# Experts of a mixture layer: the weight product and its application, taken expert by expert

## The edit

The units of the product and of the application now stand in one list, `EXPERTS`: 64 product units of expert e, and after the first three of them the 16 application units of expert e - 1; those of expert 7 come last. The weights come in 64 chunks of 512 hidden rows in a ring of three, and a unit of the product has 8 matmuls. The last addition of VectorE writes the finished weight into one SBUF tile `weT`, where the application reads it; the store to DRAM, the buffers `wev` and the load back are gone. The calculation of the gates on VectorE is cut into steps, each placed behind one addition of the first expert, and the transposes and the logits of that expert are moved between other units.

```diff
+def expert_order():
+    seq = []
+    for e in range(8):
+        for v in range(64):
+            if e >= 1 and v == 3:
+                seq += [("a", e - 1, tt) for tt in range(NT)]
+            seq.append(("p", e, v))
+    return seq + [("a", 7, tt) for tt in range(NT)]
...
-        win = [P.sb_at("win%d" % i, [128, 8, 1024], BF16, CH + i * 32 * KB) for i in range(2)]
-        wout = [P.sb_at("wout%d" % i, [128, 8, 1024], BF16, CH + i * 32 * KB + 16 * KB)
-                for i in range(2)]
+        win = [P.sb_at("win%d" % i, [128, 4, 1024], BF16, CH + i * 16 * KB) for i in range(3)]
+        wout = [P.sb_at("wout%d" % i, [128, 4, 1024], BF16, CH + i * 16 * KB + 8 * KB)
+                for i in range(3)]
+        weT = P.sb_at("weT", [128, 8, 1024], BF16, CH + 48 * KB)
         wacc = P.sb_at("wacc", [128, 8, 1024], F32, WACC)
-        wev = P.sb_at("wev", [128, 3, 1024], BF16, WEV)
-        weT = P.sb_at("weTs", [128, 4, 8, 1024], BF16, CH)
...
+        def pe_experts(pe):
             pe.wait_ge(o_res, NT)
...
+            for n, (kind, e, v) in enumerate(EXPERTS):
+                if kind == "a":
+                    if v == 0:
+                        pe.wait_ge(p_dve, (e + 1) * 56)
+                    pe.wait_ge(*evacuated(n - 3))
+                    for nh in range(2):
+                        for a in range(ND):
+                            ins = pe.matmul(acc[n % 3][:, nh * 512:(nh + 1) * 512],
+                                            lnT[:, a, v * 128:(v + 1) * 128],
+                                            weT[:, a, nh * 512:(nh + 1) * 512],
+                                            start=(a == 0), stop=(a == ND - 1))
+                    ins.then_inc(a_mm, 1)
...
+                c, dt = e * 8 + v // 8, v % 8
+                if dt == 0:
+                    pe.wait_ge(ch_ld[c % 3], 32 * (c // 3 + 1))
+                if e == 0 and v in (2, 4, 6, 8, 10):
+                    pe_transpose_ln(pe, 1, NT - 6 + v // 2, ln_tm1)
+                if e == 0 and v == 14:
+                    pe_logits(pe)
+                if n >= 3:
+                    pe.wait_ge(*evacuated(n - 3))
+                for a in range(4):
+                    for nh in range(2):
+                        ins = pe.matmul(acc[n % 3][:, nh * 512:(nh + 1) * 512],
+                                        win[c % 3][:, a, dt * 128:(dt + 1) * 128],
+                                        wout[c % 3][:, a, nh * 512:(nh + 1) * 512],
+                                        start=(a == 0), stop=(a == 3))
+                ins.then_inc(p_mm, 1)
...
+        def dve_experts(dve):
...
+                k, dt = divmod(v, 8)
+                dve.wait_ge(p_mm, e * 64 + v + 1)
+                if k == 1:
+                    dve.wait_ge(p_act, e * 8 + dt + 1)
+                else:
+                    dve.wait_ge(p_dve, e * 56 + (k - 2) * 8 + dt + 1)
+                if k < 7:
+                    dst = wacc[:, dt, :]
+                else:
+                    dst = weT[:, dt, :]
+                    if e >= 1 and dt == 0:
+                        dve.wait_ge(a_mm, e * NT)
+                dve.tensor_tensor(dst, acc[n % 3][:, :], wacc[:, dt, :],
+                                  ALU.add).then_inc(p_dve, 1)
+                if e == 0 and v >= 16:
+                    dve_gates(dve, v - 16)
...
-            for w in range(64):
-                e, dt = divmod(w, 8)
-                sp.wait_ge(p_dve, e * 24 + 16 + dt + 1)
-                sp.dma_start(out=weT_dram[e, :, dt, :], in_=wev[:, w % 3, :]
-                             ).then_inc(we_st[w % 3], 16)
...
-            for e in range(2, 8):
-                if e >= 4:
-                    sp.wait_ge(a_mm, (e - 3) * NT)
-                sp.dma_start(out=weT[:, e % 4], in_=weT_dram[e]).then_inc(we_ld[e % 4], 16)
...
+            for c in range(64):
+                e, k = divmod(c, 8)
                 if c == 0:
                     pool.wait_ge(dec_dve, DVE_TAB)
-                elif c == 1:
+                elif c == 2:
                     pool.wait_ge(o_mm, NT)
-                else:
-                    pool.wait_ge(p_mm, (c - 1) * 8)
...
+                elif c >= 3:
+                    pool.wait_ge(p_mm, (c - 2) * 8)
+                pool.dma_start(out=win[c % 3][:],
+                               in_=W["w_in"][e, k * 512:(k + 1) * 512, :]
+                               .rearrange("(p a) d -> p a d", p=128)).then_inc(ch_ld[c % 3], 16)
```

More of the change, by code:

```diff
@@ L362 @@
 RING, TBANK = unit_counts()
+def expert_order():
[6 more added lines that the diff above has]
+    return seq + [("a", 7, tt) for tt in range(NT)]
+EXPERTS = expert_order()
 def attention_steps():
@@ L423, in build_program @@
         W[name] = nc.dram_tensor(name, shape, F32, kind="ExternalInput").ap()
-    weT_dram = nc.dram_tensor("weT", [8, 128, 8, 1024], BF16, kind="Internal").ap()
     den_dram = nc.dram_tensor("den", [32, 2, 512], F32, kind="Internal").ap()
@@ L544, in build_program @@
         xr_ld = [sem("xr_ld%d" % i) for i in range(4)]
-        ch_ld = [sem("ch_ld%d" % i) for i in range(2)]
-        we_st = [sem("we_st%d" % i) for i in range(3)]
-        we_ld = [sem("we_ld%d" % i) for i in range(4)]
+        ch_ld = [sem("ch_ld%d" % i) for i in range(3)]
         l_st = [sem("l_st%d" % i) for i in range(4)]
@@ L562, in build_program @@
         p_mm, p_act, p_dve = sem("p_mm"), sem("p_act"), sem("p_dve")
-        lg_mm, g_dd, g_q, g_set = sem("lg_mm"), sem("g_dd"), sem("g_q"), sem("g_set")
+        lg_mm, g_dd, g_q = sem("lg_mm"), sem("g_dd"), sem("g_q")
         a_mm, a_ev = sem("a_mm"), sem("a_ev")
@@ L1062, in dve_layer0 @@
             dve_normalise(dve, 1, 7, lambda i: xres[:, i, :], ln_tm1)
[L1066 to L1073, removed]
-            pe.wait_ge(o_res, NT)
[L1075 to L1111, removed]
+        def evacuated(n):
+            kind, e, v = EXPERTS[n]
+            if kind == "a":
+                return a_ev, e * NT + v + 1
+            if v < 8:
+                return p_act, e * 8 + v + 1
+            return p_dve, e * 56 + v - 7
@@ new lines, in pe_experts @@
+        def pe_experts(pe):
+            pe.wait_ge(o_res, NT)
+            for n, (kind, e, v) in enumerate(EXPERTS):
+                if kind == "a":
+                    if v == 0:
[8 more added lines that the diff above has]
+                    ins.then_inc(a_mm, 1)
+                    if e == 7 and v >= 5:
+                        pe_transpose_ln(pe, 2, v - 5, ln_tm2)
+                    continue
+                c, dt = e * 8 + v // 8, v % 8
[14 more added lines that the diff above has]
+                ins.then_inc(p_mm, 1)
+            for i in range(NT - 5, NT):
+                pe_transpose_ln(pe, 2, i, ln_tm2)
@@ new lines, in pe_logits, with act_experts @@
+        def pe_logits(pe):
+            pe.wait_ge(l_te[1], NT)
+            for tt in range(NT):
+                for a in range(ND):
+                    ins = pe.matmul(pS[:, tt * 8:(tt + 1) * 8],
+                                    lnT[:, a, tt * 128:(tt + 1) * 128], wgT[:, a, :],
+                                    start=(a == 0), stop=(a == ND - 1))
+            ins.then_inc(lg_mm, 1)
+        def act_experts(act):
+            for n, (kind, e, v) in enumerate(EXPERTS):
+                if kind == "p" and v < 8:
+                    act.wait_ge(p_mm, e * 64 + v + 1)
@@ L1112, in act_product @@
                     if e >= 1:
-                        act.wait_ge(p_dve, (e - 1) * 24 + 16 + dt + 1)
-                    act.activation(wacc[:, dt, :], acc[v % 3][:, :],
+                        act.wait_ge(p_dve, (e - 1) * 56 + 48 + v + 1)
+                    act.activation(wacc[:, v, :], acc[n % 3][:, :],
                                    AF.Identity).then_inc(p_act, 1)
-        def dve_gates(dve):
+                if kind == "p" and e == 0 and v in (2, 4, 6, 8, 10):
+                    act_evac_ln(act, 1, NT - 6 + v // 2)
@@ L1118, in dve_gates @@
+                if kind == "p" and e == 0 and v == 32:
+                    act.wait_ge(g_dd, 1)
+                    act.activation(mo_gs[:, 3, :], mo_gs[:, 2, :], AF.Exp).then_inc(g_q, 1)
+        def dve_gates(dve, step):
             m1n, m2n, dd, qq, invd, glo = (mo_gs[:, i, :] for i in range(6))
             lg = mo_lg
-            dve.wait_ge(lg_mm, 1)
-            dve.tensor_copy(lg[:], pS[:, 0:128].rearrange("p (a b) -> p a b", a=16))
-            dve.drain()
-            dve.reduce_max(m1n, lg[:], AX.X, negate=True)
@@ L1176, in pe_apply @@
[L1176 to L1190, removed]
-                    ins.then_inc(a_mm, 1)
-                    if e == 7 and tt >= 5:
-                        pe_transpose_ln(pe, 2, tt - 5, ln_tm2)
-            for i in range(NT - 5, NT):
-                pe_transpose_ln(pe, 2, i, ln_tm2)
@@ L1197, in dve_apply @@
-        def dve_apply(dve):
-            for e in range(8):
-                for tt in range(NT):
-                    j = e * NT + tt
```

(112 more changed lines are left out.)

## What the kernel has to compute

```python
logits = (xt @ w_gate.T).astype(jnp.float32)
top_logits, top_idx = jax.lax.top_k(logits, TOP_K)          # TOP_K = 2
top_gates = jax.nn.softmax(top_logits, axis=-1).astype(x.dtype)
gates = (jax.nn.one_hot(top_idx, E, dtype=x.dtype) * top_gates[..., None]).sum(axis=1)
y = jnp.zeros_like(xt)
for e in range(E):                                          # E = 8
    h = xt @ w_in[e].T                                      # w_in[e]:  4096 x 1024
    y = y + gates[:, e:e + 1] * (h @ w_out[e].T)            # w_out[e]: 1024 x 4096
```

## The kernel as it stood

| | us |
|---|---|
| time, median of 3 runs (2851.44 to 3091.29) | 2863.89 |
| the profiled execution, its time | 2853.56 |
| the profiled execution, its span (core 5, the slowest) | 2852.0 |
| spans of the eight cores | 2822.6 to 2852.0 |
| TensorE busy with matmuls, share of the span | 92% |
| VectorE, ScalarE busy | 45%, 31% |
| first matmul of the product to first of the application | 506.4 to 1465.1 |
| first to last start of the application's matmuls | 1465.1 to 1911.4 |
| granted TensorE clock, mean of core 5 | 0.968 |

### Its profile

The page is one execution under the profiler, slowest core; times in us unless marked ns, Lnnn a source line. Parts: engine busy times, 40 slices in busy tenths (PEclk is TensorE's granted clock), DMA queues, the critical chain, the costliest instruction groups (busy, mean ns, idle before and its releaser), DMA issues.

```text
span 2852.0 us, 36923 instructions; the slowest of 8 cores (2822.6 to 2852.0 us)
## 1 busy us (share of the span) xinstructions
PE 2624.9 (92%) x13414; PEld 1111.8 (39%) x13414; DVE 1280.4 (45%) x1781; ACT 873.5 (31%) x1073; POOL 193.9 (7%) x189
## 2 busy tenths in 40 slices
PE   2899988999999998999999999989999999978999
PEld 1455544444444443434444444443222222224331
DVE  5455557322132221313233333385777777768002
ACT  2455541201101001010100000024677777852660
POOL 0000000000000000000000000002211121113000
PEclk9999998999999999999999999999999999998995
DMA  7111133688888898897860100021222111027002
GB/s 167 16 20 20 20 63 119 115 155 159 162 154 170 156 153 164 145 173 153 160 189 30 60 30 0 1 89 55 56 56 56 52 56 41 16 43 135 1 1 118
DMA packets 56206, 251.61 MB, mean 88 GB/s; under 512 B 15762, under 2 KB 21026, under 8 KB 45026
## 3 DMA queue, kind: packets, MB, share of 16 engines
q0 software_dynamic: 20128, 156.30, 31.9%
q1 hardware_dynamic: 35186, 92.87, 9.5%
q10 hardware_dynamic: 720, 0.09, 0.0%
HBM read 375.90 MB, written 29.62 MB: 142 GB/s over the span
## 4 chain that ended last, share of the span: by engine, by line
PE 66%; DMA 15%; DVE 9%; issue 4%; DVEq 3%; ACT 3%; SPq 0%; POOL 0%; ACTq 0%; POOLq 0%
DMA wout<-w_outT 8%; PE pR L1095 7%; PE pY L1095 6%; PE pG L1095 6%; DMA weT<-wev 5%; PE pY L1187 5%; PE pR L1187 5%; PE pG L1187 5%; PE pR L628 4%; PE pS L1345 3%; PE pY L1403 3%; PE pT L1345 3%; PE pY L1405 3%; PE pR L634 2%; ACT eS L1414 2%
## 5 line engine op out<-in xcount | busy, mean ns | idle before, releaser
L1435 DVE TENSOR_TENSOR eS<-eS,toep 128x1024 bf16<-128x1024 bf16 x456 | 349.0, 778 | 140.3 <-ACT eS L1414 139.4
L1095 PE MATMUL pY<-wout,win 128*128 128x512 bf16 x1376 | 319.3, 386 | 18.2 <-DVE wev L1172 12.4
L1095 PE MATMUL pR<-wout,win 128*128 128x512 bf16 x1360 | 310.7, 382 | 15.7 <-DVE wev L1172 10.3
L1095 PE MATMUL pG<-wout,win 128*128 128x512 bf16 x1360 | 310.7, 382 | 15.1 <-DVE wev L1172 10.3
L1414 ACT ACTIVATE eS<-pR 128x1024 bf16<-128x1024 f32 x228 | 234.7, 1029 | 83.5 <-PE pR L1386 83.2
L1414 ACT ACTIVATE eS<-pG 128x1024 bf16<-128x1024 f32 x228 | 234.7, 1029 | 62.9 <-PE pG L1386 62.2
L1403 PE MATMUL pY<-eS,vt 128*65 128x512 bf16 x456 | 177.0, 388 | 45.2 <-DVE stB L1449 35.1
L1095 PEld LDWEIGHTS pY<-wout,win 128*128 128x128 bf16 x1376 | 135.9, 99 | 188.1 <-issue 33.0
L1095 PEld LDWEIGHTS pR<-wout,win 128*128 128x128 bf16 x1360 | 133.1, 98 | 181.2 <-issue 25.3
L1095 PEld LDWEIGHTS pG<-wout,win 128*128 128x128 bf16 x1360 | 133.4, 98 | 179.2 <-issue 22.3
L628 PE MATMUL pR<-lnT,ipw 128*128 128x512 bf16 x768 | 185.4, 387 | 0.5 <-ACT xraw L665 0.3
(11 more groups left out here) (232 smaller groups left out, 3079.9 us busy)
## 6 DMA issues: line engine op xcount, KB each, us to landing
win<-w_in POOLq DMA_DIRECT2D x32, 2048.0 KB, 16.9
wout<-w_outT POOLq DMA_DIRECT2D x32, 2048.0 KB, 27.3
weT<-wev SPq DMA_DIRECT2D x64, 256.0 KB, 6.7
weTs<-weT SPq DMA_DIRECT2D x8, 2048.0 KB, 8.5
toep<-toep SPq DMA_DIRECT2D x8, 1984.0 KB, 9.6
xs<-x SPq DMA_DIRECT2D x16, 512.0 KB, 5.2
xres<-x SPq DMA_DIRECT2D x4, 2048.0 KB, 19.4
invb<-inv SPq DMA_DIRECT2D x64, 128.0 KB, 2.9
```

Source lines behind the costliest of these rows:

```text
L1095: ins = pe.matmul(acc[v % 3][:, nh * 512:(nh + 1) * 512], win[c % 2][:, a, dt * 128:(dt + 1) * 128], wout[c % 2][:, a, nh * 512:(nh + 1) * ...
L1435: dve.tensor_tensor(es, es, toep[:, p % 2, :, off:off + 512], ALU.mult).then_inc(sc_al, 1)
```

## Forecast, written ahead of the run

The prediction took TensorE to set the pace, its own work unchanged. Store waits 33, weight waits 10 and clock 17, less 2 for gate steps, gave 58 us off 2853.6: 2796 us, range 2780 to 2835.

## On the chip

Faster: a run takes 2.3% less time than it did.

The changed kernel takes 2792.61 us (median of 5 runs, the lowest 2790.39), the kernel before 2866.76 us in the same comparison (lowest 2851.44). The ratio is 0.9772, with a 95% interval of 0.9749 to 0.9794. The profiled execution, on its slowest core, has a span of 2788.8 us where that of before had 2852.0, so 63.2 us are to be explained.

A forecast was written before the change was run, and what follows sets the result against it.

The forecast's parts named there:

- The wait for store buffers: In every expert's last quarter TensorE waits for VectorE, which waits for stores: 32.9 us in 12 waits, predicted to go.
- The wait for weights: In the product TensorE waits 9.9 us for weights; two half chunks of lead and refilling during applications return nearly all.
- two half chunks of lead: In the product's weight loads, three half chunks give this lead; one ground for regaining nearly all of 9.9 us.
- The other ground: In the application, each 55 us stretch refills the weight ring, helping regain nearly all of 9.9 us of weight waits.
- The clock: After long TensorE waits, clock 0.66 over 5 us loses about 1.7 us; over some ten of 20 waits, 17 us.
- The cost of the smaller units: In the product, 8-matmul units put VectorE at about 72%, hidden by three accumulators; first expert's gate steps cost 2 us.
- The sum: Over the whole kernel: 33 + 10 + 17 - 2 = 58 us off 2853.6.
- The strongest rival: In the product, half chunks taking 15 us, not 13.7, cost 62 us: about 2858, no gain; no separate chance given.

## Afterwards

### Why the prediction was right

**The main cause.** In the kernel before, two buffers gave a weight load no slack: a full chunk landed 27.3 us after its issue and was computed in 27.4 us. The stores of the finished weight to DRAM run on the same DMA engines, and whatever time they took from the loads, TensorE lost. The loss showed mostly as a wait for a store buffer, but it was one loss with two names. With eight store buffers instead of three, and nothing else changed, the time was the same (ratio 0.9995), and on one core 42.2 us of waits, nearly all for store buffers, became 38.8 us, nearly all for weights. With seven eighths of the stores left out, and the two-buffer loads kept, a chunk landed after 26.5 us, the kernel took 2802.58 us (ratio 0.9816), and of the 42.8 us of waits for store buffers and weights 9.3 us were left. An expert took 119 us in the kernel before (the first of the last additions of experts 0 and 7 started at 605.36 and 1439.22 us), where TensorE alone needs 64 x 8 x 0.215 = 110 us. The bandwidth was not used up: an expert moves 16 x 1.049 = 16.8 MB of weights and 2.1 MB of stores, and a kernel that moved these same 18.9 MB with deeper buffers had a product without waits.

**The change had two remedies, and either is enough for most of the gain.** Stores gone, but for one in eight: 2802.58 us. Stores and loads back kept, but a ring of three half chunks and eight store buffers: 2797.21 us, the changed kernel's time within the interval. Here the DMA engines were busy at a share of 0.95 in place of 0.84, because the next load was always issued before the last had landed. Taking turns by itself added nothing that was measured. But the parts hold each other up: with the stores put back into the changed kernel, and at most three of them under way, it took 2855.85 us (with no such limit 2795.07 us); with two buffers of half chunks in place of three it took 2837.75 us.

**The wait for store buffers (predicted 33 us).** It went: 32.9 us before, none after. The prediction's ground, that nothing is stored any more, is right: with seven eighths of the stores left out 5.9 us of this wait stayed. But it priced this wait and the one for weights as two independent terms, and that step was wrong. If only the wait is taken away and the stores stay, the waits for weights grow by nearly as much; if the stores go, most of the waits for weights go with them, 3.4 us left of 9.9. The sum held because the change removed the stores themselves. The mechanism shows in the kernel before at one expert's end (start, duration, engine, instruction, and the idle time before it with its releaser):

```profile
957.47 0.54 POOL L1283 DMA_DIRECT2D wout<-w_outT  x1
...
961.41 30.54 SPq L1242 DMA_DIRECT2D weT<-wev  x8
...
979.26 1.23 DVE L1172 TENSOR_TENSOR wev<-pY,wacc 128x1024 bf16<-128x1024 f32 x1 [11.02 <-DMA weT<-wev]
...
980.63 5.30 PE L1095 MATMUL pY<-wout,win 128*128 128x512 bf16 x16 [3.49 <-DVE wev L1172]
```

The first store is issued at 961.4, 4 us behind a weight load, and the buffer that it empties is released at 979.26, 17.8 us later. VectorE has stood for 11.02 us, and TensorE, which has three accumulators of slack, for 3.49 us. The DMA queues between 961 and 979 us, loads first and then stores (packets, MB, share of the 16 engines):

```profile
q0 software_dynamic: 195, 2.93, 95.0%
q1 hardware_dynamic: 146, 0.27, 4.4%
```

The Trainium skill, "DMA: Bandwidth & Descriptors", section "Queues, rings and completion order", says that each DMA engine takes turns between its queues a packet at a time. By that rule each packet of a store waits for about one packet of a load, and the trace agrees. The 146 packets are little more than one store, 9 for each engine. Beside them each engine moved 195 / 16 = 12 packets of the loads, of 2.93 MB / 195 = 15 KB, and each took 0.95 x 18 x 16 / 195 = 1.4 us. That is 17 us, an estimate from these two lines, of the 17.8 that the store took. The last store of all, issued at 1464.7 us with the queues empty, landed in 2.2 us.

**The wait for weights (predicted 10 us, nearly all back).** 9.9 us before, none after. The ground that the prediction gave, two half chunks of lead, is borne out for half chunks: with two buffers of them in place of three, 36.0 us of such waits stood. But with full chunks the old two buffers left only 3.4 us once the stores were gone. The other ground, that the application refills the ring, was not needed: with all eight products ahead of the applications there was no wait either.

**The clock (predicted 17 us).** The waits that vanished sum to 32.9 + 1.9 + 9.9 + 1.5 + 1.2 = 47.4 us, of which 1.7 came back, 45.7 net, and the stage is 64.4 us shorter, so 18.7 us came from elsewhere. The clock over the product rose from 0.98 to 1.00, and 0.02 x 958.7 is 19 us, by rounded numbers. The trace accounts for nearly all of it. Seven units of 16 matmuls behind waits of 3.2 to 6.0 us, one in each of the first seven experts, took 5.2 to 5.3 us where others took 3.6, which makes 12 us. About 20 waits cost 0.16 us each beyond the idle time shown, since a matmul is busy for 0.379 us but is followed by the next after 0.215, another 3 us. The first expert's transposes waited 1.9 us less. Some 2 us are not assigned. So the prediction's 17 us were 12: seven slow units and not ten. Other small items made up for it.

**The cost of the smaller units (predicted 2 us).** None is seen in the changed kernel: no product matmul waits for VectorE, which is at 71% inside a product (the prediction said about 72%), and the gate steps delay nothing.

**The sum (predicted 58 us).** The stage is 64.4 us shorter: 45.7 us of waits net where 43 were predicted, 12 of clock where 17 were, no cost where 2 were, and 7 us that were not in the sum. That the total came within 7 us owes something to errors that cancel; the mechanism, waits for stores and weights with a slow clock behind them, is the right one.

**The strongest rival (2858 us if a half chunk lands later than it is computed).** The prediction feared the load's pace if a half chunk took 15 us to land, more than the 13.7 us of its computation. It does land later than that, 14.5 us, and nothing waits. The rival took the time to landing for the pace. With two loads under way each has the engines for part of the time, so its landing is late, while the pace is the bytes over the bandwidth. What counts is landing time against lead, and a ring of three gives a lead of 27.4 us. With two buffers in place of three the lead is 13.7 us, the landing 14.0 us, and the rival comes true in part, at 2837.75 us.

### What to carry to other kernels

A wait names the transfer that came last, not the one that is to blame. When loads and stores share the DMA engines and the loads have no slack, take the stores out for a trial before you buy buffers for them: here more store buffers alone brought nothing, and leaving out seven eighths of the stores brought 1.8%. Look at where the DMA engines run dry, too: three half chunks took less SBUF than two full ones (48 KB in place of 64 KB of each partition) and, with enough store buffers, raised the DMA share from 0.84 to 0.95. Judge a load by its time to landing against its lead, not against the computation of one buffer.

### What the runs showed of the hardware

- How long a 256 KB store takes to land depends on what it is issued beside. In the changed kernel with its stores unlimited it was 2.0 us at the least, 21.9 in the median and 26.6 at the most; with at most three under way the median was 3.0 and the longest 13.4 us.
- Beside a load that casts from float32, a store of 9 packets on each DMA engine landed after 17.8 us, while each engine moved about 12 load packets of 15 KB, 1.4 us each.
- A DMA share of 0.84 over the product was not the limit: the same bytes moved at 158 GB/s for each core with two full buffers and at 167 GB/s and a share of 0.95 with three halves and eight store buffers, all eight cores at work.
- A wait of TensorE of about 3.5 us was followed by a granted clock of 0.66 on average over the next 5 us, a mix of the two levels 1.2 and 2.4 GHz. In the kernel before, the units behind waits of up to 2.19 us took the usual 3.61 us, and those behind waits of 3.18 us and more took 5.2 to 5.3 us. Between them the length of the wait did not decide: in the kernel with eight store buffers a unit took 5.30 us behind a wait of 2.71 us, and another 3.61 us behind one of 2.89 us.
